# Four output buffers for the last two tiles of the first sequence, and a reordered setup, in a macaron transformer layer

## The diff under test

Output blocks of tiles 6 and 7 of the first sequence go round all four slots (`n % 4`) instead of two. In the setup the transposed `Wq` (`wqf_s`) is loaded in two halves of 2 MB, small loads are issued ahead of them, and on GpSimd's queue two small loads go ahead of tile 0 of `x`. Row sums of chunks 0 to 4 are taken by VectorE with two reductions; ScalarE keeps chunks 5 to 7. The memsets of `gte_s` and `mg_s` move from VectorE to GpSimd, between its loads of tiles 2 and 3, with semaphore `g_one`.

```diff
     def ob_slot(si, n):
-        return 2 + n % 2 if joined(si) else n % 4
+        return 2 + n % 2 if joined(si) and n % (4 * NT) < 4 * (NT - 2) else n % 4
...
 sync_program
         e.dma_start(out=cols_s[:], in_=cols_l).then_inc(S["ld_cols"], 16)
-        e.dma_start(out=wqf_s, in_=wqT_l).then_inc(S["ld_wqf"], 16)
         e.dma_start(out=eyef_s[:], in_=eye_l).then_inc(S["ld_eye"], 16)
         e.dma_start(out=inner_s[:], in_=inner_l).then_inc(S["ld_set"], 16)
         e.dma_start(out=pairs_s[:], in_=pairs_l).then_inc(S["ld_set"], 16)
+        e.dma_start(out=wqf_s[:, 0:4], in_=wqT_l[:, 0:4]).then_inc(S["ld_wqf0"], 16)
+        e.dma_start(out=chan_s[:], in_=chan_l).then_inc(S["ld_set"], 16)
+        e.dma_start(out=hb_s[:], in_=hb_l).then_inc(S["ld_set"], 16)
+        e.dma_start(out=wka_s[:], in_=wka_l).then_inc(S["ld_set"], 16)
+        e.dma_start(out=wqf_s[:, 4:NCH], in_=wqT_l[:, 4:NCH]).then_inc(S["ld_wqf1"], 16)
         for n in others[0::2]:
             e.sem_clear(S[n])
         e.sem_inc(go, 1)
-        e.dma_start(out=chan_s[:], in_=chan_l).then_inc(S["ld_set"], 16)
-        e.dma_start(out=hb_s[:], in_=hb_l).then_inc(S["ld_set"], 16)
-        e.dma_start(out=wka_s[:], in_=wka_l).then_inc(S["ld_set"], 16)
...
-                for s in range(2, 4):
-                    e.wait_ge(S["d_ob%d" % s], 16 * 2 * NT * si)
+                for s in range(4):
+                    e.wait_ge(S["d_ob%d" % s], 16 * ob_by[si - 1][s])
...
 gpsimd_program
-        xn_load(0, 0, 0, 4)
         e.dma_start(out=wqab_s[:], in_=wqa_l).then_inc(S["ld_small"], 16)
         e.dma_start(out=wa_s[:, :, FM:NY], in_=woutT_l).then_inc(S["ld_small"], 16)
+        xn_load(0, 0, 0, 4)
...
-        for t in range(1, NT):
+        for t in range(1, 3):
+            xn_load(0, t, 0, 4)
+        e.memset(gte_s[64:128, :], 0.0).then_inc(S["g_one"], 1)
+        e.memset(mg_s[64:128, :], 0.0)
+        e.wait_ge(S["g_one"], 1)
+        e.memset(gte_s[64:65, :], 1.0).then_inc(S["g_one"], 1)
+        for t in range(3, NT):
             xn_load(0, t, 0, 4)
...
 vector_program
-        e.memset(gte_s[64:128, :], 0.0)
-        e.memset(mg_s[64:128, :], 0.0)
...
-        e.memset(gte_s[64:65, :], 1.0)
...
+        e.wait_ge(S["ld_wqf0"], 16)
+        e.tensor_reduce(out=wmean_s[:, 0, 0:4], in_=wqf_s[:, 0:4, :], axis=AX.X,
+                        op=ALU.add).then_inc(S["v_wm"], 1)
+        e.wait_ge(S["ld_wqf1"], 16)
+        e.tensor_reduce(out=wmean_s[:, 0, 4:5], in_=wqf_s[:, 4:5, :], axis=AX.X,
+                        op=ALU.add).then_inc(S["v_wm"], 1)
...
 scalar_program
-        e.wait_ge(S["ld_wqf"], 16)
-        for c in range(NCH):
+        e.wait_ge(S["ld_wqf1"], 16)
+        for c in range(5, NCH):
```

More of the change, by code:

```diff
@@ L162, in build_in @@
     names = ["ld_eye", "ld_small", "ld_cols", "ld_set", "ld_win",
-             "ld_wqf", "ld_wout", "ld_wtT",
+             "ld_wqf0", "ld_wqf1", "ld_wout", "ld_wtT",
              "p_late", "p_xt", "s_xt", "v_xt", "ld_wq", "ld_wk", "ld_wkT", "ld_wt", "ld_r2b", "d_wqc", "d_wtb", "ld_r1b", "ld_wkb", "d_park",
@@ L167, in build_in @@
              "p_pj", "v_pj", "v_t0", "v_var0", "s_r0", "s_ln", "s_sqa", "s_sqc", "v_st", "p_tr", "s_sT",
-             "v_e2", "v_h", "p_dg", "s_g", "p_wg1", "v_xw", "v_gy", "v_t1", "v_hb1", "v_ss1", "v_var1",
+             "v_h", "p_dg", "s_g", "p_wg1", "v_xw", "v_gy", "v_t1", "v_hb1", "v_ss1", "v_var1",
              "s_r1", "s_ri", "v_sc", "p_rr", "s_rr",
@@ L183, in build_in @@
     go = stk.enter_context(nc.semaphore("sem_go"))
-    sync_first = ["ld_win", "ld_cols", "ld_wqf", "ld_eye", "ld_set"]
+    sync_first = ["ld_win", "ld_cols", "ld_wqf0", "ld_wqf1", "ld_eye", "ld_set"]
     pool_first = ["ld_xN%d" % t for t in range(NT)] + ["ld_small"]
@@ L227, in ob_slot @@
     def ob_slot(si, n):
-        return 2 + n % 2 if joined(si) else n % 4
-    ob_no, ob_used = {}, [0] * 4
+        return 2 + n % 2 if joined(si) and n % (4 * NT) < 4 * (NT - 2) else n % 4
+    ob_no, ob_used, ob_by = {}, [0] * 4, []
     for n in range(4 * NT * nseq):
@@ L234, in build_in @@
         ob_used[s] += 1
+        if n % (4 * NT) == 4 * NT - 1:
+            ob_by.append(list(ob_used))
     def n_steps(si):
@@ L651, in phase_a @@
                     e.wait_ge(S["s_g"], g_no["a", 0, k - 2])
+                    e.wait_ge(S["g_one"], 2)
                     e.wait_ge(S["v_xw"], 3 * (k - 2))
@@ L894, in corrections @@
             e.wait_ge(S["s_g"], g_no["a", si + 1, t])
-            e.wait_ge(S["g_one"], si * NT + t + 1)
+            e.wait_ge(S["g_one"], si * NT + t + 3)
             for v in range(2):
@@ L977, in vector_program @@
         e.tensor_tensor(out=e2_s[:], in0=eyeb_s[:, 0:FM], in1=eyeb_s[:, FM:128],
-                        op=ALU.add).then_inc(S["v_e2"], 1)
-        e.wait_ge(S["v_e2"], 1)
+                        op=ALU.add).then_inc(S["v_wm"], 1)
+        e.wait_ge(S["v_wm"], 1)
         for h in range(NP):
@@ L1009, in vector_program @@
         i.then_inc(S["v_win"], 1)
+        e.wait_ge(S["ld_wqf0"], 16)
[3 more added lines that the diff above has]
+        e.tensor_reduce(out=wmean_s[:, 0, 4:5], in_=wqf_s[:, 4:5, :], axis=AX.X,
+                        op=ALU.add).then_inc(S["v_wm"], 1)
         def centred():
-            e.wait_ge(S["s_wm"], NCH)
+            e.wait_ge(S["s_wm"], NCH - 5)
+            e.wait_ge(S["v_wm"], 3)
             e.tensor_scalar(out=wmean_s[:, 1, :], in0=wmean_s[:, 0, :], scalar1=-1.0 / D,
                             scalar2=None, op0=ALU.mult).then_inc(S["v_wm"], 1)
-            e.wait_ge(S["v_wm"], 1)
+            e.wait_ge(S["v_wm"], 4)
             for c in range(NCH):
@@ L1462, in scalar_program @@
         e.wait_ge(go, 2)
-        e.wait_ge(S["ld_wqf"], 16)
-        for c in range(NCH):
-            if c >= 1:
-                e.wait_ge(S["s_wm"], c)
+        e.wait_ge(S["ld_wqf1"], 16)
+        for c in range(5, NCH):
+            if c > 5:
+                e.wait_ge(S["s_wm"], c - 5)
             e.activation(out=junk_s[:], in_=wqf_s[:, c, :], func=AF.Copy, bias=0.0,
                          scale=1.0, accum_out=wmean_s[:, 0, c:c + 1]).then_inc(S["s_wm"], 1)
-        e.wait_ge(S["s_wm"], NCH)
+        e.wait_ge(S["s_wm"], NCH - 5)
         e.wait_ge(S["v_const"], 1)
@@ L1522, in row @@
         def row(si, t, in_):
+            if si == 0 and t == 0:
+                e.wait_ge(S["g_one"], 2)
             e.wait_ge(S["p_rr"], si * NT + t + 1)
```

## What the kernel has to compute

```python
def ffn(x):      # 64 channels, 16 inner units each
    s = x @ Win + bin_
    h = relu(s[..., None] * W1 + b1)
    g = einsum('btmh,mh->btm', h, W2) + b2
    return g @ Wout + bout

def attn(x):     # Fastformer: 16 heads of 64, S = 4096, D = 1024
    q, k = x @ Wq + bq, x @ Wk + bk
    q_w = softmax((q @ Wqa + bqa) / 8, axis=1)       # over the tokens
    pooled_q = einsum('bsh,bshd->bhd', q_w, heads(q))
    qk = k * pooled_q
    k_w = softmax((qk @ Wka + bka) / 8, axis=1)
    pooled_k = einsum('bsh,bshd->bhd', k_w, heads(qk))
    return (pooled_k * q) @ Wt + bt + q

x = x + 0.5 * ffn(layernorm(x))      # x: [16, 4096, 1024] float32
x = x + attn(layernorm(x))
x = x + 0.5 * ffn(layernorm(x))
```

## The kernel as it stood

| | before |
|---|---|
| time, median of 3 runs | 801.59 us (800.82 to 804.09) |
| the profiled execution's own time | 797.82 us |
| span of its slowest core (core 1) | 796.3 us |
| spans of the eight cores | 789.8 to 796.3 us |
| mean granted TensorE clock, by core | 0.855 to 0.868 |
| PE / DVE / ACT / POOL busy, core 1 | 79% / 57% / 35% / 5% |

### One profiled run, no edit

One profiled execution on the slowest core, in us unless ns is written; L12 is line 12 of the kernel. 1 busy time (PEld: TensorE's weight loads), 2 busy tenths in 40 slices (PEclk: granted clock), 3 DMA queues, 4 the chain that ended last, 5 costly groups with the idle time before them and its releaser, 6 DMA issues.

```text
span 796.3 us, 18036 instructions; the slowest of 8 cores (789.8 to 796.3 us)
## 1 busy us (share of the span) xinstructions
PE 631.9 (79%) x6542; PEld 376.0 (47%) x6542; DVE 450.7 (57%) x1179; ACT 279.7 (35%) x559; POOL 35.8 (4%) x57
## 2 busy tenths in 40 slices
PE   1367767557599999999999964566899999999974
PEld 1355555446345555444545431466355555555531
DVE  4264667504312456777778776422423568777876
ACT  0873894300021255454544534200111233323320
POOL 1100100000000100010000000100000000000000
PEclk9989898555599999999999976555799999999986
DMA  8999994997663954865785774853000002232225
GB/s 235 123 177 205 167 175 79 121 291 144 136 88 128 162 92 120 188 141 140 180 178 119 183 201 166 221 191 111 1 1 1 7 35 105 95 113 113 98 115 212
DMA packets 43656, 106.65 MB, mean 134 GB/s; under 512 B 5356, under 2 KB 9708, under 8 KB 41904
## 3 DMA queue, kind: packets, MB, share of 16 engines
q0 software_dynamic: 16688, 38.71, 32.2%
q1 hardware_dynamic: 26880, 66.77, 24.4%
HBM read 96.47 MB, written 46.40 MB: 179 GB/s over the span
## 4 chain that ended last, share of the span: by engine, by line
PE 63%; DVE 15%; issue 10%; DMA 5%; ACT 4%; DVEq 1%; SPq 0%; ACTq 0%; POOL 0%; POOLq 0%
PE psum L866 25%; PE psum L831 6%; PE psum L720 4%; PE psum L869 3%; PE psum L606 3%; PE psum L597 3%; PE psum L879 3%; PE psum L888 3%; DVE r_s L1416 2%; DMA r_s<-wqT_l 2%; DVE hbuf_s L1057 2%; DMA xy_d<-xy_s 2%; PE psum L749 2%; PE psum L809 1%; PE psum L587 1%
## 5 line engine op out<-in xcount | busy, mean ns | idle before, releaser
L866 PE MATMUL psum<-m_s,xT_s 128*128 128x512 bf16 x960 | 251.4, 378 | 3.3 <-DVE r_s L1416 3.1
L1479 ACT ACTIVATE junk_s<-xN_s 128x1024 bf16<-128x1024 bf16 x120 | 126.8, 1057 | 156.6 <-DVE xN_s L1335 150.0
L866 PEld LDWEIGHTS psum<-m_s,xT_s 128*128 128x128 bf16 x960 | 91.5, 97 | 111.8 <-issue 4.9
L1335 DVE SCALAR_TENSOR_TENSOR xN_s<-psum,stat_r,xN_s 128x512 bf16<-128x512 f32 x112 | 83.6, 749 | 83.4 <-PE psum L879 83.0
L869 PE MATMUL psum<-m_s,xT_s 128*128 128x130 bf16 x480 | 105.9, 221 | 0.0
L1057 DVE TENSOR_SCALAR hbuf_s<-sT_s,pairs_s,nb_s 128x512 bf16<-128x512 bf16 (+1 forms) x200 | 76.5, 445 | 1.2 <-ACT sT_s L1495 0.8
L1416 DVE TENSOR_TENSOR r_s<-psum,xN_s 128x512 f32<-128x512 f32 x112 | 71.1, 682 | 6.2 <-PE psum L888 5.5
L597 PE MATMUL psum<-hbuf_s,w2d_s 128*64 128x256 bf16 (+1 forms) x400 | 48.3, 335 | 11.9 <-DVE hbuf_s L1057 11.2
L831 PE MATMUL psum<-r_s 128*128 128x512 bf16 (+1 forms) x320 | 51.6, 322 | 0.1
L869 PEld LDWEIGHTS psum<-m_s,xT_s 128*128 128x128 bf16 x480 | 46.3, 97 | 7.1
L879 PE MATMUL psum<-mg_s,gte_s 128*128 128x512 bf16 x128 | 48.3, 378 | 0.0
(11 more groups left out here) (209 smaller groups left out, 785.6 us busy)
## 6 DMA issues: line engine op xcount, KB each, us to landing
out<-r_s SPq DMA_DIRECT2D x64, 512.0 KB, 2.9
xN_s<-xN POOLq DMA_DIRECT2D x8, 1024.0 KB, 23.1
xT_s<-xT POOLq DMA_DIRECT2D x8, 1024.0 KB, 11.4
xN_s<-xN POOLq DMA_DIRECT2D x16, 512.0 KB, 7.4
r_s<-wqT_l SPq DMA_DIRECT2D x1, 4096.0 KB, 18.6
r_s<-wqc_d SPq DMA_DIRECT2D x2, 2048.0 KB, 15.6
wqc_d<-m_s SPq DMA_DIRECT2D x1, 2048.0 KB, 25.2
r_s<-wtT_l POOLq DMA_DIRECT2D x1, 2048.0 KB, 21.7
```

Source lines behind the costliest of these rows:

```text
L866: e.matmul(out[:], x[:, c, blk(b)], m_s[:, c, half(v)], start=(c == 0), stop=False)
L1335: e.scalar_tensor_tensor(out=x, in0=banks[:, v, :], scalar=stats["r1"][:, nb:nb + 1], in1=x, op0=ALU.mult, op1=ALU.add).then_inc(S["v_x2"], 1)
L1479: e.activation(out=junk_s[:], in_=x, func=AF.Square, bias=0.0, scale=1.0, accum_out=stats[key][:, nb:nb + 1]).then_inc(S[name], 1)
```

## Timing with the edit

New time over old: 1.0042, so close to no change.

The changed kernel took 806.60 us (median of 20 runs) against 803.79 us for the kernel before in the same 20 rounds: a ratio of 1.0042, 95% interval 1.0024 to 1.0061. It is slower by 0.4%, where 0.6% faster was forecast. (The 801.59 us above was the median of the first three of those runs of before.) The ratios here leave out runs in which the cores of one die ran at a lower clock than the others.

What follows compares the result with a forecast made beforehand. Two waits were taken to lie on the chain that sets the end, in the setup and at the end of the first sequence's phase C: 2.5 + 2.2 = 4.7 us off 801.59 us gives 796.9 us, range 791.5 to 802 us.

Steps and rivals of the forecast that it cites:

- Three row sums instead of eight: Setup: ScalarE is free 6.2 us earlier, but its first copy waits for tile 0 of x; 2.5 us gained.
- The gain taken to the end of the kernel: From setup to the end: the setup's 2.5 us was added in full to the sum of 4.7 us.
- can give some of it back: Stretch up to about 119 us, DMA engines nine tenths busy: a wait there can return some gain; no size given.
- Four output buffers instead of two: End of first sequence's phase C: VectorE's 2.28 us idle before tile 6's third block goes; 2.2 us gained.
- The way to the other side: Setup: DMA engines keep their schedule, tile 0 comes 2 to 3 us later, later tiles late; about 803 us.
- The other part of that way: Setup: later tiles of x are late for GpSimd's memsets; part of the way to about 803 us.

## Looking back

### Why the prediction was wrong

The forecast was 796.9 us, 4.7 us off the 801.59 us of before, and 806.60 us were measured. Of the 9.7 us between them, 2.2 us are the kernel before itself (803.79 us over 20 runs) and 7.5 us the change, which cost 2.8 us instead of gaining 4.7 us.

**What costs the 0.4%.** The loss sits at a wait at about 113 us, that of VectorE for a DMA store. Tile 6 of phase A needs an `xy_s` buffer that tile 2 had, and tile 2's block must have been stored to DRAM. VectorE waited 3.5 us there in both profiles of the changed kernel and 1.4 us in the one of the kernel before (medians of the cores). With a fifth buffer, which takes this wait away, the changed kernel went from a ratio of 1.0043 (1.0022 to 1.0063) to 0.9994 (0.9970 to 1.0017) against the kernel before on the same chip, and on another chip it measured 0.9995. That the loss goes when the wait goes is shown. That the new setup is what made the wait longer is not: it rests on one pair of profiles, and the opposite stands beside it, as told below.

**Three row sums instead of eight, counted as 2.5 us gained.** The prediction said that ScalarE's first copy of turned blocks would then wait for tile 0 of x and not for the row sums of Wq. That mechanism was right. Its size was off: I let tile 0 be one microsecond later for the small loads ahead of it; it landed 2.7 us later (30.2 against 27.5 us, medians of the cores), and the copy started 1.4 us earlier (31.5 against 32.9 us).

**The gain taken to the end of the kernel.** This is the step that failed. The prediction said that a wait in the stretch with full DMA engines "can give some of it back" and then added the full 2.5 us. The wait stood in the chain of waits of the kernel before: a DMA step of 14.9 us that ends at 116 us. What ends it need not come earlier when VectorE does. Tile 2's block was issued for storing 1.1 us earlier (100.6 against 101.7 us) and landed 1.1 us later (116.6 against 115.5 us); VectorE's wait before tiles 5 and 6 grew from 1.4 to 3.5 us, and tile 6 went from being 1.2 us ahead (at tile 4) to 0.6 us behind. The new setup alone, with only two output buffers at the end of the first sequence, took the same time as the kernel before (1.0010, 0.9992 to 1.0028): nothing of the 2.5 us reached the end.

On every core of all ten profiles that store landed 0.2 to 1.3 us after the load of Wq for phase B, which GpSimd issues behind its loads of x. That the one holds up the other is argued from this agreement; no run moved that load. It was issued 1.0 us later in the changed kernel's profile (81.4 against 80.4 us), but this is no property of the new setup. On the first chip of the experiments the load was issued at 80.5 and 81.3 us with the old setup and at 79.7 and 79.8 us with the new one, and the store landed at 115.1 and 115.6 us with the old and at 113.8 and 114.5 us with the new; on the second chip it landed at 117.4 us with the old and at 116.8 to 117.4 us with the new. In the first 10 us the DMA engines carried 1.3 MB instead of 1.9 MB, with the big load now behind small ones, and by 90 us both kernels had moved 16.5 MB: the early start bought no transfer time.

**A lead that passes this point is not safe either.** With the fifth buffer in both kernels the new setup leads by 2.2 us when phase B begins and by 0.3 us one softmax later, and the two take the same time (1.0009 and 0.9995 against the kernel before, intervals of 0.2% on either side). From 138 to 235 us TensorE stalls at every 256th of its instructions or at a multiple, 9.1 us in all with the old setup and 11.7 us with the new one. With the copies of weights to DRAM of that stretch cut to an eighth (the second sequence then computes with other weights of the same size), the stalls fell to 5.7 and 6.8 us and the time to 0.9906 and 0.9881 of the kernel before. So those stalls depend on the data transfers around them, and an earlier TensorE can wait longer in them. They are not the whole account of the lost lead. With less traffic 0.8 us of a lead of 1.7 us was left at the same place, and with full traffic and four buffers the new setup alone kept its 2.5 us through this stretch, against the old setup on the same chip, and lost it later. Each of these leads is one profile against another.

**Four output buffers instead of two, counted as 2.2 us gained.** This step failed too. I read one wait of 2.28 us on the slowest core, VectorE's for a free output buffer before the third block of tile 6, and took it as removable. In that profile only two of eight cores had it for more than 0.5 us, and 3.5 us later every core needs the squares of the second sequence's tile 7, whose load lands 5.1 to 7.5 us after the first block of tile 6; ScalarE's four squares of 1.24 us each follow it. Without the slot wait ScalarE is waited for instead. The four buffers alone measured 1.0005 (0.9980 to 1.0030); by the profiles they save about 1 us in cores where the wait was 1.8 to 3.5 us.

**The way to the other side** was named nearly right: DMA engines that keep to their own schedule and a late tile 0, with 803 us. Its size was too small, 1.4 us above the 801.59 us of before where 2.8 us were measured, because the output buffers were still counted as a gain in it. The measured 0.4% lies in the band within 0.5%, which was given 0.41; the 0.07 stood for slower by over 0.5%. The other part of that way, GpSimd's memsets, shows nothing: its loads of tiles 3 to 5 landed within 0.5 us of before.

**What stays open.** Neither part alone is clearly slower, and the setup alone was measured on a chip where the changed kernel itself was not run. Whether the loss is smaller there, or needs both parts, was not tried. The kernel before with five buffers was run only on that chip (1.0009) and not on the one where the fifth buffer took the loss away, so it isn't excluded that a fifth buffer helps the kernel before there too and the loss has another source. This is no idle doubt: with the old setup, five buffers and less traffic from 141 us on, VectorE cast tile 6 on that chip at 114.5 us, while tile 2's store landed at 117.4 us, so with four buffers it would have had to wait some 3 us (an estimate from these two times), nearly as long as the changed kernel's 3.5 us. From tile 6 (0.6 us behind) to the end (3.9 us behind, medians of one profile each) the difference grows in steps that I can't tell from the spread of the granted clock's rises and falls between profiles.

### What to carry to other kernels

Before adding an early gain to the sum, follow the chain of waits to the first step that a DMA ends, and ask what sets that landing: behind full DMA engines it need not move with the engine that waits for it. Here one more buffer at that place took the changed kernel from 805.83 to 803.10 us, and the new setup alone gained nothing (1.0010). For a wait at a buffer, look on every core, and look for the wait that stands a few microseconds behind it. And before a shift of 1 us between two profiles is called the work of a change, see whether it comes back between kernels on one chip: the later landing here did not.

### What the runs showed of the hardware

TensorE's own instructions come by DMA, and they arrive later when the DMA engines carry much data. The queue list of the kernel before has

```profile
q8 instruction: 54, 0.88, 0.4%
```

which is 54 packets of 16 KB, and TensorE stalled 0.5 to 4 us at steps of 256 instructions, in stretches where matmuls are short and the DMA engines full. TensorE ran 14,002 instructions on that core, its sequencer's included, and 54 times 256 is 13,824. On core 7 of the kernel before such packets moved at 162.0, 169.2 and 177.7 us, at the start of or within the stalls that end at 164.3, 171.9 and 180.3 us. The Trainium skill, "Runtime: NRT & Kernel Launch", section Terms, says that an engine's instruction memory is refilled in blocks of 16 KiB; the trace agrees, with its packets of that size. How much traffic matters shows in the windows of 168 to 183 us (busy us of PE, PEld, DVE, ACT, POOL, clock, DMA share, GB/s). The slowest core before, and that of the kernel before with five buffers and less traffic:

```profile
168.00:183.00 15.00, 7.99 (x254) 7.71 (x254) 2.15 (x7) 0.00 (x0) 0.00 (x0) 0.50 0.96 282
```

```profile
168.00:183.00 15.00, 11.01 (x379) 10.82 (x377) 4.83 (x16) 0.00 (x0) 0.88 (x1) 0.50 0.58 82
```

At the same granted clock, 0.50 (1.2 GHz), and in the same kind of short matmuls, TensorE got through 379 of them instead of 254.

A small store is not quick for being small: the 128 KB of tile 2's block took 13.4 us from issue to landing before and 16.1 us after (medians of the cores), while 2 MB was being loaded on another queue. The Trainium skill, "DMA: Bandwidth & Descriptors", section "Queues, rings and completion order", says that a DMA engine takes turns between its queues packet by packet. From that one would expect so small a store to get through much sooner than the load; here it landed 0.2 to 1.3 us behind the load every time.
